# Weight quantization moved from the attention stage to the projections, and one pipeline stage per round in the FFN

## The diff under test

The rounding of the FFN weight is taken out of attention. It is now done in 16 half-width chunks, two after each band of the Q and K projections; a chunk's result goes to a DRAM buffer, and the whole is loaded into `wfq` at the start of attention. The FFN matmuls wait for that load once. In the FFN stage every pipeline stage gets a round of its own (offsets 0 to 8; before, 0, 1, 2, 2, 3, 3, 4, 5, 6). An unused function `layernorm` is removed.

```diff
+    wfq_d = nc.dram_tensor("wfq_d", [128, 8, 1024], BF16, kind="Internal").ap()
...
+    def quant_chain(src_fn, dst_fn, deps, extra_dst_waits=(), qs=None):
+        tA = A("S", lambda e: e.activation(qs[:, 0, :], src_fn(), AF.Abs,
+                                           bias=0.0, scale=512.0), waits=list(deps))
+        tL = A("S", lambda e: e.activation(qs[:, 1, :], qs[:, 0, :], AF.Ln,
...
+        tM = A("V", lambda e: e.tensor_scalar(qs[:, 0, :], qs[:, 1, :],
...
+        tE = A("V", lambda e: e.tensor_scalar(qs[:, 1, :], qs[:, 0, :],
...
+        tS = A("S", lambda e: e.activation(qs[:, 0, :], qs[:, 1, :], AF.Exp,
...
+        tMt = A("V", lambda e: e.tensor_scalar(qs[:, 1, :], qs[:, 0, :], 1.0,
...
+        tP = A("V", lambda e: e.scalar_tensor_tensor(qs[:, 0, :], src_fn(), 512.0,
...
+        tQ = A("V", lambda e: e.tensor_sub(qs[:, 2, :], qs[:, 0, :], qs[:, 1, :]),
...
+        tZ = A("V", lambda e: e.tensor_scalar_mul(dst_fn(), qs[:, 2, :], 2.0 ** -9),
...
+    wfp, wfp_cm = sb("wfp", (128, 512), side="right")
+    qsp, qsp_cm = sb("qsp", (128, 3, 512), side="right")
+    wfb, wfb_cm = sb("wfb", (128, 512), BF16, side="right")
...
+    def emit_wf_chunk():
+        j = wfc_state["j"]
+        ct, hf = j // 2, j % 2
+        ldw = [wfc_state["z"]] if wfc_state["z"] else [t_xT]
+        t_ldc = DM("G", lambda e, ct=ct, hf=hf: e.dma_start(
+            out=wfp[:], in_=wf3[:, ct, hf * 512:(hf + 1) * 512]), waits=ldw)
+        tzc = quant_chain(
+            lambda: wfp[:],
+            lambda hf=hf: wfb[:],
+            deps=[t_ldc] + ldw,
+            extra_dst_waits=[wfc_state["out"]] if wfc_state["out"] else (),
+            qs=qsp)
+        wfc_state["out"] = DM("G", lambda e, ct=ct, hf=hf: e.dma_start(
+            out=wfq_d[:, ct, hf * 512:(hf + 1) * 512], in_=wfb[:]), waits=[tzc])
+        wfc_state["z"] = tzc
+        wfc_state["j"] = j + 1
...
             prev_band[pi] = bt
             band_toks.append(bt)
+            emit_wf_chunk()
+            emit_wf_chunk()
...
+    t_wfqld = DM("G", lambda e: e.dma_start(out=wfq[:], in_=wfq_d), waits=bar2)
...
-            if kt in (4, 9, 13) and wf_steps and idx >= 4:
-                wf_steps.pop(0)()
...
-            mm_waits = [tk["tqe"], rot_use["ffn"].get(par)]
+            mm_waits = [tk["tqe"], rot_use["ffn"].get(par), t_wfqld]
...
-    OFF = [0, 1, 2, 2, 3, 3, 4, 5, 6]
-    for r in range(NT + OFF[-1] + 1):
-        todo = [(r - OFF[stg], stg) for stg in range(9) if 0 <= r - OFF[stg] < NT]
-        todo.sort(key=lambda x: (x[0], x[1]))
-        for st, stg in todo:
-            stage_fn(stg, st)
+    NSTG = 9
+    for r in range(NT + NSTG - 1):
+        for stg in reversed(range(NSTG)):
+            st = r - stg
+            if 0 <= st < NT:
+                stage_fn(stg, st)
```

More of the change, by code:

```diff
@@ L172, in build_nc @@
     t_ones1 = A("V", lambda e: e.memset(ones1[:], 1.0))
+    def quant_chain(src_fn, dst_fn, deps, extra_dst_waits=(), qs=None):
+        tA = A("S", lambda e: e.activation(qs[:, 0, :], src_fn(), AF.Abs,
+                                           bias=0.0, scale=512.0), waits=list(deps))
+        tL = A("S", lambda e: e.activation(qs[:, 1, :], qs[:, 0, :], AF.Ln,
+                                           bias=consts[:, C_025:C_025 + 1], scale=1.0),
+               waits=[tA, t_k])
+        tM = A("V", lambda e: e.tensor_scalar(qs[:, 0, :], qs[:, 1, :],
+                                              consts[:, C_ILN2:C_ILN2 + 1], 63.5,
+                                              ALU.mult, ALU.add), waits=[tL, t_k])
+        tE = A("V", lambda e: e.tensor_scalar(qs[:, 1, :], qs[:, 0, :],
+                                              cder[:, 0:1], cder[:, 1:2],
+                                              ALU.add, ALU.subtract), waits=[tM, t_C67])
+        tS = A("S", lambda e: e.activation(qs[:, 0, :], qs[:, 1, :], AF.Exp,
+                                           bias=0.0, scale=consts[:, C_LN2:C_LN2 + 1]),
+               waits=[tE])
+        tMt = A("V", lambda e: e.tensor_scalar(qs[:, 1, :], qs[:, 0, :], 1.0,
+                                               cder[:, 0:1], ALU.max, ALU.mult),
+                waits=[tS])
+        tP = A("V", lambda e: e.scalar_tensor_tensor(qs[:, 0, :], src_fn(), 512.0,
+                                                     qs[:, 1, :], ALU.mult, ALU.add),
+               waits=[tMt] + list(deps))
+        tQ = A("V", lambda e: e.tensor_sub(qs[:, 2, :], qs[:, 0, :], qs[:, 1, :]),
+               waits=[tP])
+        tZ = A("V", lambda e: e.tensor_scalar_mul(dst_fn(), qs[:, 2, :], 2.0 ** -9),
+               waits=[tQ] + list(extra_dst_waits))
+        return tZ
     tr_evac = {0: None, 1: None}
@@ L202, in build_nc @@
     ro, ro_cm = sb("ro", (128, 2, S), BF16, side="right")
+    wfp, wfp_cm = sb("wfp", (128, 512), side="right")
+    qsp, qsp_cm = sb("qsp", (128, 3, 512), side="right")
+    wfb, wfb_cm = sb("wfb", (128, 512), BF16, side="right")
+    wf3 = wf_h.rearrange("(ct p) d -> p ct d", p=128)
+    wfc_state = {"z": None, "out": None, "j": 0}
+    def emit_wf_chunk():
[14 more added lines that the diff above has]
+        wfc_state["j"] = j + 1
     kq_weight_tok = {0: t_wq, 1: t_wk}
@@ L304, in build_nc @@
         last_v_evac = tok
+    free(wfb_cm); free(qsp_cm); free(wfp_cm)
     free(ro_cm); free(rs_cm); free(qraw_cm); free(wb_cm)
@@ L308, in build_nc @@
     xf, xf_cm = sb("xf", (128, NT, D), side="right")
-    wfs, wfs_cm = sb("wfs", (128, 1024), side="right")
     wfq, wfq_cm = sb("wfq", (128, NC, D), BF16, side="right")
@@ L321, in build_nc @@
     t_xf = DM("SY", lambda e: e.dma_start(out=xf[:], in_=x3), waits=bar2)
[L323 to L400, removed]
@@ L402, in build_nc @@
-    build_wf_steps()
+    t_wfqld = DM("G", lambda e: e.dma_start(out=wfq[:], in_=wfq_d), waits=bar2)
     qk_ready = band_toks[-1]
@@ L586, in build_nc @@
     t_bf = DM("SY", lambda e: e.dma_start(out=bf_s[:], in_=bf_h), waits=bar3)
[L588 to L609, removed]
-                                              AF.Exp, bias=0.0, scale=-0.5), waits=[tln])
-        ts = A("V", lambda e: e.tensor_scalar(dst_fn(), src_fn(),
-                                              stat[:, c0 + 2:c0 + 3],
-                                              stat[:, c0:c0 + 1],
-                                              ALU.subtract, ALU.mult),
-               waits=[trstd] + list(dst_waits))
-        return ts
     st_tok = [dict() for _ in range(NT)]
@@ L721, in stage_fn @@
             poff = par * 1024
-            mm_waits = [tk["tqe"], rot_use["ffn"].get(par)]
+            mm_waits = [tk["tqe"], rot_use["ffn"].get(par), t_wfqld]
             last = None
             for cc in range(NC):
-                mm_waits_cc = [wf_toks[cc]] + (mm_waits if cc == 0 else [])
                 for c2 in range(2):
@@ L731, in mf @@
                                         start=(cc == 0), stop=False)
-                    last = A("T", mf, waits=mm_waits_cc if c2 == 0 else [], inc=False)
+                    last = A("T", mf,
+                             waits=mm_waits if (cc == 0 and c2 == 0) else [], inc=False)
             for c2 in range(2):
@@ L784, in stage_fn @@
             out_toks.append(DM("SY", stf, waits=[tk["o"]], close=(st == NT - 1)))
-    while wf_steps:
-        wf_steps.pop(0)()
-    rot_use["qs"][0] = wf_toks[-1]
-    OFF = [0, 1, 2, 2, 3, 3, 4, 5, 6]
-    for r in range(NT + OFF[-1] + 1):
-        todo = [(r - OFF[stg], stg) for stg in range(9) if 0 <= r - OFF[stg] < NT]
-        todo.sort(key=lambda x: (x[0], x[1]))
-        for st, stg in todo:
-            stage_fn(stg, st)
+    NSTG = 9
[4 more added lines that the diff above has]
+                stage_fn(stg, st)
     A("SY", lambda e: e.nop(), waits=[out_toks[-1]], inc=False)
```

## The computation

```python
# per core: x (2048, 1024) f32; 16 heads of 64
xq = x @ wq.T + bq; xk = x @ wk.T + bk; xv = x @ wv.T + bv
xq, xk = rope(xq), rope(xk)
attn = softmax(q @ k.T / 8)                 # per head
y = layernorm(x + attn @ v)
yq = float8_e4m3(clip(y, -448, 448))        # rounded to fp8 steps
wq8 = float8_e4m3(clip(ffn_weight, -448, 448))
out = layernorm(y + yq @ wq8.T + bias)
```

## Baseline

| | us |
|---|---|
| median of three runs | 1259.06 (1258.63 to 1259.21) |
| the profiled execution | 1258.99 |
| its span on the slowest core | 1257.5 |
| busy: TensorE / ScalarE / VectorE / GpSimd | 852.5 / 703.4 / 506.2 / 130.0 |

### Profiler output for the unedited kernel

How to read it: one execution, slowest core, us unless ns; L and a number is a source line. 1 busy time by engine, 2 the same in 40 slices (tenths; PEclk the granted TensorE clock), 3 DMA queues, 4 the chain that set the end, 5 groups by cost and what they waited for, 6 DMA issues and landing times.

```text
span 1257.5 us, 11664 instructions; the slowest of 8 cores (1249.9 to 1257.5 us)
## 1 busy us (share of the span) xinstructions
PE 852.5 (68%) x3648; PEld 318.7 (25%) x3648; DVE 506.2 (40%) x951; ACT 703.4 (56%) x745; POOL 130.0 (10%) x69
## 2 busy tenths in 40 slices
PE   1296685579787878777787777787778255455454
PEld 1242232224222222222222222222222122121221
DVE  5147768763112222222222221313131656666664
ACT  0000000000688888898888889888888454545543
POOL 0027557540000000000000000000000000000000
PEclk9888787779999899999999999999999666656766
DMA  7651351220700000000000000000000000000001
GB/s 116 105 101 33 68 100 34 55 47 1 256 29 1 1 17 1 17 1 17 1 1 17 1 17 1 17 1 18 1 1 1 17 17 17 34 34 33 34 34 67
DMA packets 15179, 42.80 MB, mean 34 GB/s; under 512 B 2192, under 2 KB 2320, under 8 KB 15120
## 3 DMA queue, kind: packets, MB, share of 16 engines
q1 hardware_dynamic: 8448, 26.33, 6.9%
q0 software_dynamic: 6672, 15.73, 6.8%
HBM read 36.81 MB, written 8.39 MB: 36 GB/s over the span
## 4 chain that ended last, share of the span: by engine, by line
PE 34%; ACT 27%; DVE 11%; issue 9%; DMA 9%; POOL 8%; SPq 2%; ACTq 0%; DVEq 0%; POOLq 0%
ACT PT L445 22%; PE ps L460 14%; PE ps_sc L432 10%; PE ps L291 4%; DMA xb<-x 3%; PE ps L728 3%; POOL rs L256 3%; POOL rs L254 3%; POOL ro L257 3%; SPq L269 1%; DMA wb<-wqT 1%; DVE zf L742 1%; ACT yqp L700 1%; DMA qT<-ro 1%; PE psb L709 1%
## 5 line engine op out<-in xcount | busy, mean ns | idle before, releaser
L445 ACT ACTIVATE PT<-ps_sc,k_s 128x1024 bf16<-128x1024 f32 x512 | 546.0, 1112 | 84.0 <-PE ps L460 78.2
L460 PE MATMUL ps<-PT,va 128*65 128x512 bf16 x1024 | 328.9, 404 | 0.8 <-ACT PT L445 0.8
L432 PE MATMUL ps_sc<-qT,kT 64*128 64x512 bf16 x1024 | 206.7, 392 | 144.1 <-ACT PT L445 135.3
L445 ACT ACT_TABLE_LOAD x1 | 1.3, 1283 | 321.5 <-PE ps_sc L432 321.5
L227 PE MATMUL ps<-xT,wb 128*128 128x512 bf16 x512 | 126.6, 414 | 49.1 <-DVE qraw L238 48.1
L432 PEld LDWEIGHTS ps_sc<-qT,kT 64*128 64x128 bf16 x1024 | 62.9, 93 | 336.1 <-issue 336.1
L499 DVE RECIPROCAL rc_sb<-ps 128x1 f32<-128x1 f32 x256 | 20.2, 151 | 277.8 <-PE ps L485 277.6
L728 PE MATMUL ps<-wfq,yqT 128*128 128x512 bf16 x256 | 91.8, 537 | 21.8 <-ACT yqT L717 21.8
L460 PEld LDWEIGHTS ps<-PT,va 128*65 128x65 bf16 x1024 | 73.1, 111 | 122.8 <-issue 122.8
L475 DVE COPY oa_sb<-ps 65x1024 f32<-65x1024 f32 x32 | 39.1, 1221 | 148.2 <-PE ps L460 148.2
L709 PE MATMUL psb<-eyebf_s,yqp 128*128 128x128 bf16 x128 | 16.2, 307 | 111.0 <-ACT yqp L700 111.0
(11 more groups left out here) (77 smaller groups left out, 700.7 us busy)
## 6 DMA issues: line engine op xcount, KB each, us to landing
xf<-x SPq DMA_DIRECT2D x1, 8192.0 KB, 29.1
out<-xf SPq DMA_DIRECT2D x16, 512.0 KB, 2.6
xb<-x POOLq DMA_DIRECT2D x4, 1024.0 KB, 9.7
qT<-ro SPq DMA_DIRECT2D x32, 128.0 KB, 2.4
kT<-ro SPq DMA_DIRECT2D x32, 128.0 KB, 2.4
wfs<-wfT POOLq DMA_DIRECT2D x8, 512.0 KB, 3.6
wb<-wqT POOLq DMA_DIRECT2D x1, 2048.0 KB, 17.3
wb<-wkT POOLq DMA_DIRECT2D x1, 2048.0 KB, 15.7
```

The costliest lines, as they stand in the source:

```text
L432: return e.matmul(ps_sc[:, slot, half * 512:(half + 1) * 512], kT[r0:r0 + 64, hp, kt * 128:(kt + 1) * 128], qT[r0:r0 + 64, hp, q0:q0 + 512 ...
L445: return e.activation(PT[:, slot, :], ps_sc[:, slot, :], AF.Exp, bias=consts[:, C_SHIFT:C_SHIFT + 1], scale=0.125)
L460: return e.matmul(ps1[0:65, base:base + 512], va[:, kt, h * 65: h * 65 + 65], PT[:, slot, half * 512:(half + 1) * 512], start=(kt == 0), s ...
```

## Expected

The prediction took VectorE to limit the projections, ScalarE attention, and mutual waits of ScalarE and VectorE the changed FFN rounds. Its sum was 1259 + 138 - 25 - 42 = 1330 us, range 1295 to 1365.

## Measured

Run time went up by 5.7%.

The changed kernel takes 1329.25 us (median of ten) against 1258.84 us; the ratio is 1.0566 (95% interval 1.055 to 1.0582), 5.7% slower. In some executions one die runs at a lower clock and the time is longer (1353.64 and 1357.44 us here, and 1271.44 and 1280.92 us, two of four, in the experiment with the DMAs ahead); the ratios leave these out.

A forecast was written before the change was run, and what follows sets the result against it.

The forecast's parts named there:

- The projections, predicted +138: Q and K projections: two quantization chains behind every rotary step add 17 us for seven bands, 19 for the last: +138 us.
- The mechanism: Projections: VectorE can't evict during the chains, about 20 us per band, and TensorE, two PSUM halves ahead, runs dry.
- the wait for a band's copies: Projections, before the rotary step: a wait of about 3 us that would hide behind the added chains.
- the main term: Projections, per band: load 3.2, chain 5.5, store 2.7, load 3.2, chain 5.5, about 20 us without VectorE eviction.
- The first load: Projections, start of a band's first chain: estimated at 3.2 us; a load of twice this size landed in 3.6 us.
- Attention, predicted -25: Attention, where ScalarE limits: 24 passes of about 1.1 us go away, 22 to 27 us, taken as -25 us.
- The FFN stage, predicted -42: Last stage: each pipeline stage in a round of its own takes the chain from earlier rounds: -42 us.
- The round: FFN stage: 16.6 us per tile before, estimated 12.5 us after, then bound by mutual waits of ScalarE and VectorE.
- that chain: FFN stage: 8.2 us from the matmuls' end through VectorE, ScalarE, transposes and eviction to the next matmuls.
- the give-back: FFN stage: two more rounds and a longer ramp give back part of the gain, leaving -42 us; no separate size given.
- The sign: Whole kernel: slower, with chance 0.95, against 0.04 faster and 0.01 within 0.2%; 1330 us against 1259.
- The case for the other side: Projections: most chains run during TensorE's two queued projections, a band grows 4 us, +32 us, time 1224 us; faster: chance 0.04.

The follow-up runs named there:

- the experiment with the DMAs ahead: Full change with buffers for two chunks, stores and the next band's loads issued in one batch after both chains: 1249.05 and 1247.83 us, ratio 0.9919 against the kernel before.

## Looking back

### Why the prediction was right

**The main cause.** The kernel is 70 us slower because the rounding of the weight, moved behind every band of the Q and K projections, stands in VectorE's program order ahead of the next eviction, with its load, store and hand-offs in line: the projections grew by 164 us (322.8 to 487.1 on one core), more than attention (-30) and the FFN stage (-65) gave back. That it is the waiting in line, not the work, was shown on the chip in two steps. With the same loads, passes and stores, but the transfers issued a band ahead, a band fell from 43.6 to 32.6 us and the kernel to 1248 us. With the passes of two chunks interleaved as well, a band took 27.0 us and the kernel 1206 us, against 1258 us before the change. Of the 164.3 us, 90.4 go when the transfers leave the chain and another 41.4 when the two chains are interleaved; 32.5 remain (the projections then end at 396.7 and at 355.3 us). In that last order VectorE has hardly a gap in the band shown, so what remains is, by that band, its own work on the passes and what GpSimd beside it costs; this rest was not taken apart further.

**The projections, predicted +138, measured +164.** The mechanism was right: TensorE can run only two PSUM halves ahead and then waits for VectorE, and its wait for evictions in the bands rose from 46 to 172 us on one core. That the wait for a band's copies, about 3 us, would hide behind the chains was right too: it fell from 3.5 to 0.2 us. The size of the main term was too low. The prediction had 3.2 + 5.5 + 2.7 + 3.2 + 5.5 = about 20 us (load, chain, store, load, chain) between the rotary step and the eviction; the trace has 5.0 + 6.3 + 3.2 + 3.3 + 6.2 = about 24 us, counting the chain's end to the next load's issue as the store's share. So a band was to grow by 17 us and the last by 19; on one core it was 20.2 us on average and 22. The first load is the largest miss: it is issued just as the eight copies of the band start. The DMA rows after show it (KB each, median us to landing):

```profile
wfp<-wfT POOLq DMA_DIRECT2D x16, 256.0 KB, 3.7
qT<-ro SPq DMA_DIRECT2D x32, 128.0 KB, 4.2
...
wfq_d<-wfb POOLq DMA_DIRECT2D x16, 128.0 KB, 2.0
```

A load of half the bytes took as long as the whole one did in attention (3.7 against 3.6 us), and the copies beside it went from 2.4 to 4.2 us; with the loads issued a band ahead the copies took 2.3 to 2.4 us again. The Trainium skill, page "DMA: Bandwidth & Descriptors", section "Anatomy of one DMA" on the GpSimd path, fits 2.0 us plus bytes over 436 GB/s, which gives an estimate of 2.6 us for this load and 2.3 us for the store. The trace is within 0.3 us of this for the store (2.0) and for the fastest load (2.8), not for the median load (3.7) or the slowest (4.9). The chains were longer because a pass of half the width is not half as long (Abs 0.63 us against 1.05, Ln 0.72 against 1.14) and each hand-off adds about 0.1 us.

**Attention, predicted -25, measured -30.** The 24 passes removed had 26.6 us of ScalarE's busy time. With the rounding moved and the FFN stage in its old order attention took 621.5 us, with the new FFN order alone 647.4 us, so the gain comes with the move. Part of the 3 us above the passes may be the clock: the granted clock in attention was 0.97 before and 1.00 after. Which share each has was not tried.

**The FFN stage, predicted -42, measured -65.** The prediction said that, with each stage in a round of its own, the chain from one tile's matmuls to the next would be taken from earlier rounds, and a round would be bound by ScalarE and VectorE. The round was right: 16.6 us before, estimated 12.5, measured 12.6. (The 8.2 us given for that chain run in the rows from VectorE's add, at 1119.10, to the next matmuls, at 1127.32, not from the matmuls' end.) The trace shows the loop that was forecast, ScalarE and VectorE waiting for one another, with TensorE off the chain. One round after the change, VectorE's add at its start and end:

```profile
1221.93 1.22 DVE L682 TENSOR_TENSOR zf<-ps,yf 128x1024 f32<-128x1024 f32 x1
...
1222.58 1.01 ACT L657 ACTIVATE yqT<-psb 128x1024 bf16<-128x1024 bf16 x1
...
1223.84 5.71 PE L667 MATMUL ps<-wfq,yqT 128*128 128x512 bf16 x16 [4.95 <-DVE qsc L630]
...
1226.57 1.06 ACT L640 ACTIVATE yqp<-qsc 128x1024 bf16<-128x1024 f32 x1 [2.98 <-DVE qsc L637]
...
1233.10 1.06 ACT L693 ACTIVATE dump_t<-zf 128x1024 f32<-128x1024 f32 x1
...
1234.43 0.16 DVE L704 SCALAR_TENSOR_TENSOR stat<-stat 128x1 f32<-128x1 f32 x1 [1.56 <-ACT dump_t L693]
1234.53 1.22 DVE L682 TENSOR_TENSOR zf<-ps,yf 128x1024 f32<-128x1024 f32 x1
```

ScalarE waits 3 us for VectorE's rounding passes, then works with hardly a gap, and VectorE then waits 1.6 us for ScalarE's square before the next add, which has no wait for TensorE. What was mis-sized is the give-back: sixteen tiles at 4.1 us less are 66 us, of which the prediction took off some 24 for two more rounds and a longer ramp. On one core, the ramp from the last exp to the first add grew by only 5.2 us (30.8 to 36.0), and the last rounds, with fewer stages left in each, shrank:

```profile
1294.59 1.22 DVE L682 TENSOR_TENSOR zf<-ps,yf 128x1024 f32<-128x1024 f32 x1
1303.73 1.22 DVE L682 TENSOR_TENSOR zf<-ps,yf 128x1024 f32<-128x1024 f32 x1 [0.38 <-PE ps L675]
1311.18 1.22 DVE L682 TENSOR_TENSOR zf<-ps,yf 128x1024 f32<-128x1024 f32 x1 [0.27 <-PE ps L675]
```

These rounds take 9.1 and 7.5 us; the last five take 48.0 us together, where five full ones take 63. That gain of 15 us pays for the longer ramp and more. The new order alone, with the rounding left in attention, gave the whole gain: 1193.6 us, 5.1% faster than before. With the rounding's move alone it took 1394.7 us.

**The sum.** 1330 us was predicted and 1329.25 measured, but the closeness is partly luck: the growth of the projections was put 26 us too low, and the gains of the other two stages together 28 us too low. The sign did not hang on this: even the 138 us forecast for the projections are more than the 95 us that the other stages gave back.

**The case for the other side** was that most of the chains would run while TensorE works off its two queued projections, so that a band would grow by only 4 us. In the change as written a band grew by 20. The kernel with the transfers ahead and the passes interleaved comes to a growth of about 4 us (27.0 us a band against 23.5, a time of 1206 us), though even there TensorE waits some 10 us for the eviction after the band shown, against 6 before.

### What to carry to other kernels

An idle engine is no free place for work whose chain crosses engines: if a link sits in the program order of the engine that limits the stage, that engine also waits for every link ahead of it that has not been started in time, loads and stores included, and doesn't pay for its own passes alone. Before work is moved, add up the chain from issue to last pass and ask what stands behind it in each engine's order; then issue the transfers a step ahead and interleave two chains. In a software pipeline, give each stage the output of the round before, and count ramp and drain together, since rounds with fewer stages are shorter.

### What was not expected of the hardware

A VectorE pass of 128x512 f32 that takes 0.48 us took 2.34 us when it started while a GpSimd operation was running (237.85 to 240.19 us, GpSimd's 237.52 to 239.90): it ended 0.3 us behind that operation. The same is seen in the rotary step. There VectorE's bf16 product takes 0.69 us when it starts just ahead of GpSimd's (231.93 against 231.97 us), and 2.4 to 2.6 us when GpSimd's operation is already running. Three rows of the kernel before:

```profile
231.93 0.69 DVE L249 TENSOR_TENSOR rs<-qraw,crep_s 128x1024 bf16<-128x1024 bf16 x1 [3.52 <-DMA kT<-ro]
231.97 2.63 POOL L254 TENSOR_TENSOR rs<-qraw,srep_s 128x1024 bf16<-128x1024 bf16 x1 [8.28 <-DMA kT<-ro]
232.54 2.61 DVE L251 TENSOR_TENSOR rs<-qraw,srep_s 128x1024 bf16<-128x1024 bf16 x1
```

The Trainium skill, page "GPSIMD Engine Reference", section "Specifications", says that GpSimd's SBUF interfaces are shared with VectorE, with contention for VectorE instructions in a two-port performance mode or with two SBUF inputs. The product has two SBUF inputs, and the trace agrees for it; in which mode the pass with one input ran, the trace does not show.

TensorE's granted clock in the FFN stage, a mix of its two levels 1.2 and 2.4 GHz, was 0.65 with the old order and 0.74 to 0.75 with the new one. It did not follow the projections: 0.63 with the long projections and the old order, 0.75 with the short ones and the new order. In the trace before, TensorE stood idle some 6 us in each 16.6 us round before its transposes and another 1.4 us before the matmuls; after, it is idle about 4 to 5 us ahead of the matmuls in a round of 12.6 us.
